# Seven products of the kernel generator go from GpSimd to VectorE, a reciprocal and two squares change place

## Chip, cores and metric

One Trainium2 chip, 8 cores, each with four of the 32 sequences; the cores share no data. The metric is device microseconds of the slowest core. Before the change the median of three runs is 241.91 us (241.39 to 241.98).

## The reference, cut to what matters

```python
def _s4d_kernel(log_dt, C, B, inv_A_real, A_imag, L):   # H = 128, N = 64, L = 1024
    dt = jnp.exp(log_dt)
    Cc = C[..., 0] + 1j * C[..., 1]          # C is the input x
    Bc = B[..., 0] + 1j * B[..., 1]
    A = -jnp.exp(inv_A_real) + 1j * A_imag
    dtA = A * dt[:, None]
    Cc = Bc[None, :, :] * Cc
    Cc = Cc * (jnp.exp(dtA) - 1.0) / A
    V = jnp.exp(dtA[:, :, None] * jnp.arange(L))
    return 2.0 * jnp.einsum('chn,hnl->chl', Cc, V).real

h = _s4d_kernel(...)                         # (32, 128, 1024)
h = h + tower(layernorm(h))                  # four layers: a scan over H, then an MLP 128-512-128
h = h + moe_lora(layernorm(h))               # base 1024x1024, router, top 2 of 8, rank 16
```

The change lies wholly in the first function. The factor B * (exp(dtA) - 1) / A is one complex number for each of the 128 x 64 pairs (h, n). Dividing by A is done as a product with the conjugate of A (the "numerators", `nu_re` and `nu_im`) and a product with 0.5 / |A|^2 (`inv2`, from the squared modulus `mod`).

## The kernel before, in words

Every core runs five engine programs side by side, ordered by semaphores. The work falls into stages.

**Seeds (0 to about 40 us).** All tiles here are 128 partitions x 128 columns unless told otherwise. SyncE issues the loads on one queue: `par[INV_A:]` (inv_A_real and log_dt), `vecs` (small constants), `par[0:INV_A]` (A_imag and B), then weights and inputs.

- VectorE computes dt, lam = -exp(inv_A_real) * dt and two exponential series (L728 to L743), the turns of the angle dt * A_imag (L775 to L789, ends with `s_turns`), and the base turns (L793 to L796, ends with `s_base`). Then it waits for ScalarE's multiples of the turns (`s_mult`) and reduces them to fractions: `turn_n[0]` (L800, L801), two groups of `turn_f` (L804, of which TensorE makes the remainders), `turn_n[1]` (L806, L807). Then come `inv2` (L810, L811, a reciprocal), the quotients (L813 to L815), the weight (L819 to L832), and products of the tables with their magnitudes (L837, four groups) and with the inputs (L845 to L851). Whole-turn reductions are all recorded at line 746, the helper's; the steps of the series at L743, the table products at L837.
- ScalarE computes exp of the clamped parameters (L516), `na` = A_imag squared (L518) and `mod` = exp(inv_A_real) squared (L520), 29 magnitudes (L526, L530: 15 and 14 exponentials), 8 + 15 + 7 multiples of the turns (L535, L540, L543), the negated means of a weight (L546), a hyperbolic tangent (L548), two sines (L550, L551), and then sines and cosines by three instructions a group (L559, L560, L562), four groups.
- GpSimd computes the seven instructions of the numerators on 128 x 128 tiles (L386 to L394: four products, a difference, a sum, and the sum of the two squares; they are called the seven products below), then some twenty instructions on 128 x 4 (L397 to L420) for the tower's recurrence, and four rounds of that recurrence, each of four instructions (L429 to L432) on 8, 16, 32 and 64 columns at most. Its queue is in order, so the 128 x 4 instructions stand behind the seven.
- TensorE sums the columns of weights (L1163, L1169), makes the remainders of the far turns (L1181, L1182), centres a weight (L1200, L1201), and finishes the recurrence (`joined`, L1211, L1212).

**Batches (about 40 to 90 us).** The heads go in 16 batches of 8. VectorE makes the two tables of a batch (`much_d`, `fine_d`: L308, L311, L868) into one of three buffers, TensorE multiplies them (L1237, L1238), ScalarE evicts (L622, L614, L616), and after every fourth batch TensorE projects a block (L1253). VectorE may start batch i when TensorE has done batch i - 3:

```python
wait(dve, s_kp, i - DB + 1)      # DB = 3
```

**Tower (about 90 to 170 us)** and **experts and output (to the end).** Both follow on the earlier stages, TensorE carries most of the time, and nothing in them is touched.

The order in each engine's queue is the order of the program text, written by hand. `step(ins)` makes an engine wait for its own instruction. The change touches `_(pool)` at L384 to L394, `_(act)` at L517 to L520, and `_(dve)` between L796 and L811.

```python
tt(base_t[:], base_t[:], base_w[:], ALU.subtract).then_inc(s_base, 1)
...
dve.wait_ge(s_const, 2)
dve.wait_ge(s_mult, 1)
step(whole_turns(tab_d[:, 1, 0], turn_n[:, 0]))
```

## Time and profile before

| | |
|---|---|
| median of three runs | 241.91 us (241.39 to 241.98) |
| the profiled execution | 241.35 us |
| span of its slowest core (core 1) | 239.6 us |
| spans of the eight cores | 238.4 to 239.6 us |
| busy: TensorE, VectorE, ScalarE, GpSimd | 87%, 84%, 54%, 36% |
| granted TensorE clock, mean of core 1 | 0.985 |

The profile is of one execution on core 1. Starts are microseconds from the start of the span. The 1.75 us between the span and the execution's time lie outside the records. The median of the runs shown is 0.56 us above the profiled execution.

### The profile page before, as it was taken

The page shows a single profiled execution, that of the slowest core. Times are in us where ns is not written, and L with a number is a line of the kernel's source. Part 1 is how long each engine was busy: PE and PEld are TensorE (multiplying, and loading weights), DVE is VectorE, ACT ScalarE, POOL GpSimd, SP SyncE. Part 2 cuts the span into 40 slices and gives each one's busy share as a digit, 9 for nine tenths or more (in the row PEclk, how much of TensorE's full clock was granted, in tenths as well). Part 3 has the DMA queues.
Part 4 walks back from the last instruction along what each step waited for, and adds up shares of the span by engine and source line. Part 5 has one row for each costly group of instructions (what it writes and reads, how often), then busy time and mean ns, then how long its engine had stood idle before and what let it go on. Part 6 is the DMA issues. An engine that isn't in the chain of part 4 may idle for free.

```text
span 239.6 us, 4440 instructions; the slowest of 8 cores (238.4 to 239.6 us)
## 1 busy us (share of the span) xinstructions
PE 208.4 (87%) x1566; PEld 177.9 (74%) x1566; DVE 201.1 (84%) x526; ACT 129.3 (54%) x324; POOL 85.5 (36%) x131
## 2 busy tenths in 40 slices
PE   0469995898989899778999999978999999999991
PEld 0443574798989897336877877867899999899891
DVE  4977999999999997899989988983879976776852
ACT  3989997599384757345767767746252210301000
POOL 3889000000000001368778878868041040230400
PEclk9999999599999999999999999999999999999999
DMA  4999980000000000000000000000000200202002
GB/s 106 306 319 315 306 306 1 0 3 0 3 0 3 3 1 4 0 0 0 3 0 1 3 0 0 4 1 0 0 3 0 88 3 0 89 3 88 0 0 88
DMA packets 5719, 12.27 MB, mean 51 GB/s; under 512 B 577, under 2 KB 3521, under 8 KB 5186
## 3 DMA queue, kind: packets, MB, share of 16 engines
q1 hardware_dynamic: 5698, 12.00, 15.6%
q8 instruction: 12, 0.20, 0.3%
q14 instruction: 9, 0.07, 0.1%
HBM read 9.90 MB, written 2.10 MB: 50 GB/s over the span
## 4 chain that ended last, share of the span: by engine, by line
PE 50%; DVE 35%; ACT 7%; issue 5%; DMA 1%; POOL 0%; DVEq 0%
PE psum L1373 6%; PE psum L1375 6%; PE psum L1374 6%; PE psum L1308 6%; PE psum L1300 6%; DVE much_d L308 5%; DVE fine_d L311 5%; PE psum L1237 3%; ACT zb L669 3%; PE psum L1253 3%; PE psum L1305 2%; PE psum L1238 2%; DVE res L889 2%; DVE tab_d L837 2%; DVE far_d L837 2%
## 5 line engine op out<-in xcount | busy, mean ns | idle before, releaser
L1237 PE MATMUL psum<-much_d,fine_d 128*64 128x64 f32 x256 | 32.9, 232 | 3.0 <-DVE much_d L868 3.0
L1373 PE MATMUL psum<-wbh,xh 128*128 128x324 f32 (+1 forms) x96 | 33.4, 348 | 0.0
L1375 PE MATMUL psum<-wbh,xl 128*128 128x324 f32 (+1 forms) x96 | 32.5, 338 | 0.0
L1374 PE MATMUL psum<-wbl,xh 128*128 128x324 f32 (+1 forms) x96 | 32.5, 338 | 0.0
L1238 PE MATMUL psum<-much_d,fine_d 128*64 128x64 f32 x256 | 32.3, 229 | 0.0
L1237 PEld LDWEIGHTS psum<-much_d,fine_d 128*64 128x64 f32 x256 | 26.5, 145 | 4.5 <-DVE much_d L868 3.8
L444 POOL TENSOR_TENSOR rsk<-rsk,powers 128x3 f32<-128x3 f32 (+1 forms) x2 | 1.4, 715 | 72.9 <-DVE rsk L882 72.9
L622 ACT ACTIVATE kt<-psum 64x256 f32<-64x256 f32 (+1 forms) x32 | 18.9, 592 | 15.6 <-PE psum L1238 15.4
L1238 PEld LDWEIGHTS psum<-much_d,fine_d 128*64 128x64 f32 x256 | 26.6, 146 | 0.0
L470 POOL TENSOR_TENSOR wbl<-wraw,wbh 128x580 fp32r<-128x580 f32 x16 | 24.8, 1550 | 0.0
L657 ACT ACTIVATE hid<-psum,vecs 128x128 f32<-128x128 f32 x64 | 18.2, 368 | 7.5 <-PE psum L1300 7.5
L1300 PE MATMUL psum<-zb,w 128*128 128x128 f32 x128 | 18.4, 287 | 3.5 <-ACT zb L669 3.5
L1169 PE MATMUL psum<-wraw,over_l 128*128 128x512 f32 (+1 forms) x48 | 19.1, 547 | 2.0 <-DMA wraw<-wcat_t 2.0
L308 DVE TENSOR_TENSOR much_d<-xw,far_d 128x512 f32<-128x512 f32 x32 | 20.6, 684 | 0.1
L1300 PEld LDWEIGHTS psum<-zb,w 128*128 128x128 f32 x128 | 15.5, 191 | 6.9 <-ACT zb L669 6.9
L311 DVE TENSOR_TENSOR fine_d<-tab_d 128x512 f32<-128x512 f32 x32 | 20.6, 684 | 0.0
L1375 PEld LDWEIGHTS psum<-wbh,xl 128*128 128x128 f32 x96 | 18.0, 188 | 1.5
L1373 PEld LDWEIGHTS psum<-wbh,xh 128*128 128x128 f32 x96 | 18.1, 189 | 1.3
L1374 PEld LDWEIGHTS psum<-wbl,xh 128*128 128x128 f32 x96 | 18.1, 188 | 1.3
L1308 PE MATMUL psum<-w,hid 128*128 128x128 f32 x128 | 18.5, 288 | 0.0
L1308 PEld LDWEIGHTS psum<-w,hid 128*128 128x128 f32 x128 | 15.5, 191 | 1.9
L505 POOL TENSOR_TENSOR rso<-rso,powers 128x1 f32<-128x1 f32 x4 | 2.6, 647 | 39.5 <-DVE rso L1094 39.5
(249 smaller groups left out, 517.7 us busy)
## 6 DMA issues: line engine op xcount, KB each, us to landing
wraw<-wcat_t SPq DMA_DIRECT2D x4, 1160.0 KB, 15.1
w<-w_t SPq DMA_DIRECT2D x2, 1024.0 KB
out<-h SPq DMA_DIRECT2D x8, 162.0 KB, 3.7
out<-h SPq DMA_DIRECT2D x4, 188.0 KB, 2.4
winm<-win_t SPq DMA_DIRECT2D x1, 512.0 KB, 6.9
woraw<-wout_t SPq DMA_DIRECT2D x1, 512.0 KB, 13.1
lbraw<-lora_b SPq DMA_DIRECT2D x1, 512.0 KB, 13.5
bbase<-bbase_in SPq DMA_DIRECT2D x1, 512.0 KB, 14.2
```

The costliest lines, as they stand in the source:

```text
L308: yield tt(dst.rearrange("p h (a c) -> p h a c", c=C), xw[:, part, t, :].unsqueeze(2).broadcast_to(wide_x), far[:, part, :, t].rearrange(" ...
L311: yield tt(dst.rearrange("p h (b a) -> p h b a", a=8), near[:, part, 0, t].unsqueeze(2).broadcast_to(wide_p), near[:, 1 - part, 1, t].unsq ...
L470: tt(wbl[:, k, n], wraw[:, k, n], wbh[:, k, n].bitcast(F32), ALU.subtract).then_inc(w_lo, 1)
L622: ins = a(dst, src, ACT.Copy)
L1169: ins = mm(psum[:, bank, 0:cols_.stop - cols_.start], over_l[:], wraw[:, k, cols_], start=(k == 0), stop=(k == A - 1))
L1237: mm(o, fine_d[:, s % DB, 0, h], much, start=True, stop=False)
L1238: ins = mm(o, fine_d[:, s % DB, 1, h], much, start=False, stop=True)
L1300: mm(psum[:, bank, at:at + H], w1[:, lay, f * P:(f + 1) * P], zb[:, u], start=True, stop=True).then_inc(t_w1, 1)
L1308: ins = mm(psum[:, STREAM[c], 0:D], hid[:, u, f], w2[:, lay, f], start=False, stop=(f == FC - 1), skip_group_check=True)
L1373: mm(dst, xh[:, u, k, :], wbh[:, k, o:o + n], start=(k == 0), stop=False)
L1374: mm(dst, xh[:, u, k, :], wbl[:, k, o:o + n], start=False, stop=False)
L1375: return mm(dst, xl[:, u, k, :], wbh[:, k, o:o + n], start=False, stop=(bank == 4 and k == A - 1))
```

## The change

GpSimd's seven instructions are issued by VectorE, right behind the base turns and ahead of its wait for the multiples. `inv2` and its reciprocal move from behind the last reduction (L807) to ahead of the wait for the last multiples. ScalarE's two squares move from ahead of the magnitudes to behind them.

```diff
-            b_ = par[:, A_IM]                       # GpSimd
-            pool.wait_ge(s_par[1], 16)
-            tt(nu_re, par[:, B_IM], b_, ALU.mult)
-            tt(nu_im, par[:, B_RE], b_, ALU.mult)
-            pool.wait_ge(s_ea, 1)
-            tt(nb, par[:, B_RE], a_, ALU.mult)
-            step(tt(nc_, par[:, B_IM], a_, ALU.mult))
-            tt(nu_re, nu_re, nb, ALU.subtract)
-            tt(nu_im, nu_im, nc_, ALU.add)
-            pool.wait_ge(s_ea, 3)
-            tt(mod, mod, na, ALU.add).then_inc(s_numer, 1)
...
             a(near_exp[:], ex, ACT.Exp).then_inc(s_ea, 1)      # ScalarE
-            act.wait_ge(s_par[1], 16)
-            a(na, par[:, A_IM], ACT.Square).then_inc(s_ea, 1)
-            act.wait_ge(s_ea, 2)
-            a(mod, a_, ACT.Square).then_inc(s_ea, 1)
...
                 ins.then_inc(s_mag, 1)
+            act.wait_ge(s_par[1], 16)
+            a(na, par[:, A_IM], ACT.Square).then_inc(s_ea, 1)
+            act.wait_ge(s_ea, 2)
+            a(mod, a_, ACT.Square).then_inc(s_ea, 1)
             act.wait_ge(s_turns, 1)
...
             tt(base_t[:], base_t[:], base_w[:], ALU.subtract).then_inc(s_base, 1)   # VectorE
 
+            b_ = par[:, A_IM]
+            tt(nu_re, par[:, B_IM], b_, ALU.mult)
+            tt(nu_im, par[:, B_RE], b_, ALU.mult)
+            tt(nb, par[:, B_RE], a_, ALU.mult)
+            step(tt(nc_, par[:, B_IM], a_, ALU.mult))
+            tt(nu_re, nu_re, nb, ALU.subtract)
+            tt(nu_im, nu_im, nc_, ALU.add)
+            dve.wait_ge(s_ea, 3)
+            tt(mod, mod, na, ALU.add).then_inc(s_numer, 1)
+
             dve.wait_ge(s_const, 2)
             dve.wait_ge(s_mult, 1)
...
                 whole_turns(far_d[:, 0, rows.start + 1:rows.stop + 1], turn_f[:, rows]).then_inc(s_whole, 1)
+            dve.wait_ge(s_numer, 1)
+            step(ts(inv2, mod, 0.5, None, ALU.mult))
+            v.reciprocal(inv2, inv2).then_inc(s_inv, 1)
             dve.wait_ge(s_mult, 4)
             step(whole_turns(tab_d[:, 0, 1], turn_n[:, 1]))
             tt(turn_n[:, 1], turn_n[:, 1], tab_d[:, 0, 1], ALU.subtract).then_inc(s_frac, 1)
 
-            dve.wait_ge(s_numer, 1)
-            step(ts(inv2, mod, 0.5, None, ALU.mult))
-            step(v.reciprocal(inv2, inv2))
+            dve.wait_ge(s_inv, 1)
             dve.wait_ge(s_vecs, 16)
             ts(inv2s, inv2, vec(SIDE), None, ALU.mult)
```

Of the kernel before, what the change touches and what calls it, by code (L numbers as in the profile page):

```python
# [12 lines left out]
ALU = mybir.AluOpType  # L13
ACT = mybir.ActivationFunctionType
# [73 lines left out]
A_IM, B_RE, B_IM, INV_A, LOG_DT, NPAR = 0, 1, 2, 3, 4, 5  # L88
# [48 lines left out]
def build_program(nc, x1, x2, params, vecs_in, bin_in, win_t, w1_t, w2_t, b2_in, wout_t, wcat_t, bbase_in,  # L137
                  lora_b, out):
    with ExitStack() as ctx:
        def sem(name):  # L140
            return ctx.enter_context(nc.semaphore(name))

        def held(stack, name, shape, dt=F32):
            return stack.enter_context(nc.sbuf_tensor(name, shape, dt))
# [38 lines left out]
        par = held(front, "par", [P, NPAR, H])  # L183
# [6 lines left out]
        nident = held(front, "nident", [P, P])  # L190
# [62 lines left out]
        s_par = [sem(f"s_par{k}") for k in range(2)]  # L253
# [13 lines left out]

        s_tab, s_tanh = sem("t_tab"), sem("t_tanh")

        s_clamp, s_ea, s_low, s_nident, s_parts, s_joined, s_turned, s_whole, s_rem, s_rest_dt = (  # L270
            sem("k_" + n) for n in ("clamp", "ea", "low", "nident", "parts", "joined", "turned", "whole", "rem", "rest_dt"))

        (t_bn, t_mv, t_xn, t_tp, t_s) = ([sem(f"t_{n}{w}") for w in "12"] for n in ("bn", "mv", "xn", "tp", "s"))
        t_ve, t_rs = sem("t_ve"), sem("t_rs")
# [15 lines left out]
        lam, psi, sh, sn, t0, t1, kk, low, turns = (col[:, i] for i in range(9))  # L290
# [4 lines left out]
        a_, dt_near, dt_ = near_exp[:, 0], near_exp[:, 1], ex[:, 1]  # L295
# [56 lines left out]
        def _(pool):  # L352
            g = nc.gpsimd
            tt = g.tensor_tensor
# [18 lines left out]
            def step(ins):  # L373

                done[0] += 1
                ins.then_inc(s_pool, 1)
                pool.wait_ge(s_pool, done[0])
# [3 lines left out]


            (r2, zero, rad, inv, cr, ci, mag, c1, c2, c3, _, _, ire, iim) = (cols[:, i] for i in range(14))
            b_ = par[:, A_IM]  # L384
            pool.wait_ge(s_par[1], 16)
            tt(nu_re, par[:, B_IM], b_, ALU.mult)  # L386
            tt(nu_im, par[:, B_RE], b_, ALU.mult)
            pool.wait_ge(s_ea, 1)
            tt(nb, par[:, B_RE], a_, ALU.mult)
            step(tt(nc_, par[:, B_IM], a_, ALU.mult))  # L390
            tt(nu_re, nu_re, nb, ALU.subtract)
            tt(nu_im, nu_im, nc_, ALU.add)
            pool.wait_ge(s_ea, 3)
            tt(mod, mod, na, ALU.add).then_inc(s_numer, 1)  # L394

            pool.wait_ge(s_vecs, 16)
            step(tt(r2, v(ZRE), v(ZRE), ALU.mult))  # L397
            step(tt(c1, v(ZIM), v(ZIM), ALU.mult))
# [111 lines left out]
        def _(act):  # L510
            a = nc.scalar.activation
# [2 lines left out]
            a(nident[:], ident[:], ACT.Copy, scale=-1.0).then_inc(s_nident, 1)  # L514
            act.wait_ge(s_clamp, 1)
            a(near_exp[:], ex, ACT.Exp).then_inc(s_ea, 1)  # L516
            act.wait_ge(s_par[1], 16)  # L517
            a(na, par[:, A_IM], ACT.Square).then_inc(s_ea, 1)  # L518
            act.wait_ge(s_ea, 2)
            a(mod, a_, ACT.Square).then_inc(s_ea, 1)  # L520

            act.wait_ge(s_lam, 1)
            act.wait_ge(s_const, 2)
# [4 lines left out]
            for half in range(2):  # L528
                for j in range(1, NEAR):
                    ins = a(mag_n[:, half, :, j], low, ACT.Exp, scale=STEPS[half] * j)  # L530
                ins.then_inc(s_mag, 1)
            act.wait_ge(s_turns, 1)
            act.wait_ge(s_vecs, 16)
            for j in range(NEAR):
# [180 lines left out]
        def _(dve):  # L715
            v = nc.vector
            tt, ts, stt = v.tensor_tensor, v.tensor_scalar, v.scalar_tensor_tensor
            done = [0]

            def step(ins):  # L720

                done[0] += 1
                ins.then_inc(s_dve, 1)
                dve.wait_ge(s_dve, done[0])
# [20 lines left out]
            def whole_turns(dst, src):  # L745
                return ts(dst, src, ROUND, -ROUND, ALU.add, ALU.add)
# [48 lines left out]
            step(whole_turns(base_w[:], base_t[:]))  # L795
            tt(base_t[:], base_t[:], base_w[:], ALU.subtract).then_inc(s_base, 1)  # L796

            dve.wait_ge(s_const, 2)
            dve.wait_ge(s_mult, 1)
            step(whole_turns(tab_d[:, 1, 0], turn_n[:, 0]))  # L800
            tt(turn_n[:, 0], turn_n[:, 0], tab_d[:, 1, 0], ALU.subtract).then_inc(s_frac, 1)  # L801
            for i, rows in enumerate(FAR_PARTS):
                dve.wait_ge(s_mult, 2 + i)
                whole_turns(far_d[:, 0, rows.start + 1:rows.stop + 1], turn_f[:, rows]).then_inc(s_whole, 1)  # L804
            dve.wait_ge(s_mult, 4)
            step(whole_turns(tab_d[:, 0, 1], turn_n[:, 1]))  # L806
            tt(turn_n[:, 1], turn_n[:, 1], tab_d[:, 0, 1], ALU.subtract).then_inc(s_frac, 1)  # L807

            dve.wait_ge(s_numer, 1)
            step(ts(inv2, mod, 0.5, None, ALU.mult))  # L810
            step(v.reciprocal(inv2, inv2))  # L811
            dve.wait_ge(s_vecs, 16)
            ts(inv2s, inv2, vec(SIDE), None, ALU.mult)  # L813
            step(tt(q_re, nu_re, inv2, ALU.mult))
# [688 lines left out]
```

## Rows read from the trace of the kernel before

**Rows 1.** The page's costliest groups: busy us, mean ns | idle us before.
```profile
L308 DVE TENSOR_TENSOR much_d<-xw,far_d 128x512 f32<-128x512 f32 x32 | 20.6, 684 | 0.1
```
**Rows 2.** Chain of work that ended last, in time: start, us, what.
```profile
14.04 2.58 ACT turn_n L535 x8
...
19.51 1.74 ACT turn_n L543 x7
```
**Rows 3.** Timeline of VectorE, 5 to 10 us: start, us, instruction, [idle before it].
```profile
5.20 0.29 DVE L743 SCALAR_TENSOR_TENSOR ex<-ex 128x128 f32<-128x128 f32 x1
...
5.66 0.29 DVE L743 SCALAR_TENSOR_TENSOR ex<-ex 128x128 f32<-128x128 f32 x1
...
6.19 0.29 DVE L743 SCALAR_TENSOR_TENSOR ex<-ex 128x128 f32<-128x128 f32 x1
6.39 0.49 DVE L737 TENSOR_SCALAR ex<-ex 128x128 int32<-128x128 f32 x1
...
9.98 0.29 DVE L772 SCALAR_TENSOR_TENSOR ex<-ex 128x128 f32<-128x128 f32 x1
```
**Rows 4.** Timeline of GpSimd, 6 to 24 us.
```profile
6.35 0.45 POOL L386 TENSOR_TENSOR wcol<-par 128x128 f32<-128x128 f32 x1 [3.38 <-DMA par<-params]
...
9.10 0.50 POOL L394 TENSOR_TENSOR wcol<-wcol 128x128 f32<-128x128 f32 x1
9.56 0.25 POOL L397 TENSOR_TENSOR cols<-vecs 128x4 f32<-128x4 f32 x1
...
16.49 0.21 POOL L429 TENSOR_TENSOR tmp_s<-turn_t 128x8 f32<-128x8 f32 x1
...
23.68 0.25 POOL L432 TENSOR_TENSOR turn_t<-tmp_s 128x32 f32<-128x32 f32 x1
```
**Rows 5.** Timeline of ScalarE, 6 to 27 us.
```profile
6.30 0.31 ACT L518 ACTIVATE wcol<-par 128x128 f32<-128x128 f32 x1 [2.73 <-DMA par<-params]
...
9.85 3.48 ACT L530 ACTIVATE mag_n<-col 128x128 f32<-128x128 f32 x14
...
25.23 1.13 ACT L562 ACTIVATE tab_d<-tab_d,vecs 128x1024 f32<-128x1024 f32 x1
```
**Rows 6.** Timeline of VectorE, 14 to 28 us.
```profile
14.83 0.44 DVE L796 TENSOR_TENSOR base_t<-base_t,base_w 128x256 f32<-128x256 f32 x1
16.73 0.69 DVE L746 TENSOR_SCALAR tab_d<-turn_n 128x1024 f32<-128x1024 f32 x1 [1.45 <-ACT turn_n L535]
...
19.54 0.65 DVE L746 TENSOR_SCALAR far_d<-turn_f 128x896 f32<-128x896 f32 x1 [0.20 <-ACT turn_f L540]
21.27 0.69 DVE L746 TENSOR_SCALAR tab_d<-turn_n 128x1024 f32<-128x1024 f32 x1 [1.08 <-ACT turn_n L543]
...
23.14 0.33 DVE L810 TENSOR_SCALAR wcol<-wcol 128x128 f32<-128x128 f32 x1
...
24.50 0.29 DVE L813 TENSOR_SCALAR wcol<-wcol,vecs 128x128 f32<-128x128 f32 x1
...
27.87 2.28 DVE L837 TENSOR_TENSOR tab_d<-tab_d,mag_n 128x2048 f32<-128x2048 f32 x1
```
**Rows 7.** Timeline of SyncE's issues, the second of them.
```profile
1.18 0.41 SPq L330 DMA_DIRECT2D vecs<-vecs_in  x1
```
**Rows 8.** DMA issues: KB, median us from issue to landing.
```profile
vecs<-vecs_in SPq DMA_DIRECT2D x1, 33.5 KB, 3.2
```
**Rows 9.** Windows of TensorE: us, busy (instructions), granted clock, DMA share, GB/s.
```profile
43.60:47.10 3.50, 3.49 (x33) 0.50 0.00 0
...
48.00:50.00 2.00, 2.00 (x28) 0.94 0.00 0
49.55:51.45 1.90, 1.90 (x10) 1.00 0.00 0
51.45:53.35 1.90, 1.90 (x33) 1.00 0.04 9
```
**Rows 10.** Timeline of VectorE at the start of its sixth batch.
```profile
56.01 1.29 DVE L308 TENSOR_TENSOR much_d<-xw,far_d 128x512 f32<-128x512 f32 x2
```

More of the change, by code:

```diff
@@ L268, in build_program @@
         s_tab, s_tanh = sem("t_tab"), sem("t_tanh")
-        s_clamp, s_ea, s_low, s_nident, s_parts, s_joined, s_turned, s_whole, s_rem, s_rest_dt = (
-            sem("k_" + n) for n in ("clamp", "ea", "low", "nident", "parts", "joined", "turned", "whole", "rem", "rest_dt"))
+        s_clamp, s_ea, s_low, s_nident, s_parts, s_joined, s_turned, s_whole, s_rem, s_rest_dt, s_inv = (
+            sem("k_" + n) for n in ("clamp", "ea", "low", "nident", "parts", "joined", "turned", "whole", "rem", "rest_dt", "inv"))
         (t_bn, t_mv, t_xn, t_tp, t_s) = ([sem(f"t_{n}{w}") for w in "12"] for n in ("bn", "mv", "xn", "tp", "s"))
```

## The prediction

> **What bounds the kernel now.** I read the costliest groups first, then the chain of work that ended last, then the timelines of VectorE, GpSimd and ScalarE over the first 40 us, last the windows of TensorE. In the batches VectorE is the bound: its 32 table products of line 308 have 0.1 us of idle time ahead of them in all [rows 1]. So whatever lets the first batch start earlier moves the batches and what hangs on them. Before the batches the chain runs through VectorE's series to the turns, at 14.04 goes over to ScalarE for its 30 multiples (8, 15 and 7), comes back to VectorE at 21.25, and stays there [rows 2, 6]. VectorE has two holes on the way, 1.45 us behind the base turns and 1.08 us ahead of the last reduction, both spent waiting for ScalarE [rows 6]. The series shows a third loss, which the change may remove: from 6.39 to 9.98 VectorE's instructions take up to twice their usual time [rows 3], and GpSimd's seven run from 6.35 to 9.60 [rows 4].
>
> **Term 1, the series without its neighbour.** Undisturbed, a pair of dependent steps, a tensor_scalar and a scalar_tensor_tensor, takes 5.66 - 5.20 = 0.46 us; two scalar_tensor_tensor take 6.19 - 5.66 = 0.53 [rows 3]. Between 6.39 and 9.98 stand two pairs of the first kind and two of the second: 2 x 0.46 + 2 x 0.53 = 1.98 us, where the trace has 3.59. The difference is 1.6 us on core 1. When GpSimd goes on with 128 x 4 instructions at 9.56 [rows 4], VectorE is at once back at 0.29 us [rows 3], while ScalarE runs its magnitudes to 13.33 [rows 5]: so the neighbour is GpSimd and not ScalarE. Other cores have their seven products a little earlier or later against the series, so I take 1.5 and leave 1.3 to 1.6 for the range. Lower end: 0, were the slow stretch not GpSimd's doing.
>
> The turns come as much earlier, and ScalarE must be free for them. Its squares and magnitudes take 13.33 - 6.30 = 7.03 us [rows 5]. They now begin with the magnitudes as soon as lam stands, before the load that the squares wait for has landed. Even starting at 5.20, when the series is already under way, they are done at 12.2, and the turns are due at 12.4. So the squares cost nothing, and VectorE's wait for them, some 3 us later, costs nothing.
>
> **Term 2, the reciprocal.** L810 and L811 occupy the path from 23.14 to 24.50, 1.36 us [rows 6]. Moved, they start when the second far reduction is through (19.54 + 0.65, less the 0.08 by which independent instructions overlap: 20.11), and need 1.36 less the last step's wait: VectorE would be ready at about 21.4 for a reduction that starts at 21.27. An overflow of 0.1. Gain 1.25, upper end 1.36. Next in line is ScalarE's first group of sines and cosines: it ends at 25.23 + 1.13 = 26.36 [rows 5] on the old scale. VectorE's table product, now at 27.87 [rows 6], would come at 26.6, so ScalarE is just not the bound, with 0.2 us to spare.
>
> **The seven on VectorE.** Independent 128 x 128 instructions start 0.20 apart (6.19 to 6.39) [rows 3]. Behind L796 (14.83 + 0.44 - 0.08 = 15.19) four products start by 15.8, the step ends at 16.1, three more follow, the last ends at 16.8. The reduction that starts at 16.73 [rows 6] slips by under 0.1, and 0.20 us of idle time ahead of the second far reduction [rows 6] takes that up. Cost nothing, as long as each product takes its 0.29 us. If this cover went, they would cost 7 x 0.21 = 1.5 us.
>
> **What GpSimd now does earlier.** It no longer stands at the load of A_imag and B; `vecs` lands about 3.2 us after an issue at 1.18 [rows 7, 8], so the 128 x 4 work begins near 4.4 in place of 9.56, 5.2 us earlier. Those instructions didn't slow VectorE. The recurrence, sixteen instructions from 16.49 to 23.68 [rows 4], then starts near 11.3 and its wide rounds (32 and 64 columns) fall at 13.2 to 15.5, just on the seven products (13.6 to 15.3 on the new scale). By columns: 1.6 us were lost beside 7 x 128 columns of GpSimd, 1.8 ns a column; the two rounds have 288 columns, 0.5 us if all of it falls on VectorE, and 0.2 of it is taken up as above. Lower bound 0. I take 0.05, near the low end, because most of such a short instruction is not data.
>
> **Sum.** 1.5 + 1.25 - 0.05 = 2.7 us against the profiled execution: 241.35 - 2.7 = 238.65. The median of the runs is 0.56 above that execution, which gives 239.2. I name 239.1.
>
> **Does it arrive?** VectorE's first batch comes 2.7 earlier, but TensorE's work ahead of it doesn't: its column sums follow the landing of a weight, so the remainders, the centring and the two joins hardly move. Its first batch, at 43.6 before [rows 9], can start no earlier than 40.9 and no later than 43.6; I take the middle, 42.2. At a granted clock of 0.50 (1.2 GHz) a batch takes about 3.4 us, at 1.00 (2.4 GHz) 1.9; the third join takes 1.9 at full clock [rows 9]. Before, the clock rose at 48. If it does so again: batches 0 and 1 done by 48.6, the join by 50.5, batch 2 by 52.4. VectorE needs that one for its sixth batch, 56.01 [rows 10] - 2.7 = 53.3. It holds with 0.9 us to spare.
>
> **Rivals.**
> - **The products collide (0.10).** On the old trace 7 GpSimd instructions cost VectorE 1.6 us, 0.23 each, whatever their share of data. Eight instructions of the two wide rounds would then cost 1.8 us, of which 0.2 is taken up and some falls outside the products: 1.3 lost, 241.35 - 2.7 + 1.3 = 239.95. For it: the seven products have two inputs each in SBUF, and GpSimd's rounds read SBUF. Against it: such a round's instruction is short, 0.25 us where the seven products took 0.45 to 0.50 [rows 4]. The Trainium skill (SBUF — State Buffer, "Who interferes with whom") has this rule: a VectorE instruction with two SBUF inputs and a GpSimd instruction that reads SBUF contend, and whoever issued first holds the shared ports for its whole instruction. By that rule, the trace agrees in the slow stretch, and the collision is the likelier the longer GpSimd's instructions are.
> - **The slow stretch is not GpSimd's (0.05).** Then only term 2 remains: 241.35 - 1.25 = 240.1. The edges at 6.35 and 9.60 speak against it.
> - **TensorE's clock, the side on which it gets slower (0.11).** The place is VectorE's wait for batch 2. TensorE now starts its batches 1.4 us earlier while VectorE is 2.7 ahead, so the same low clock costs more. The spare 0.9 us is used if the clock stays at 0.50 until 50; from there each microsecond costs about 0.45. Until about 56 the gain is gone (0.06, time 241.3, no change). If it stays through batch 3: batches 0 and 1 by 49.1, the join (3.8) by 52.9, batch 2 by 56.3, 3.0 late, batch 3 by 59.75, another 0.3: 241.35 - 2.7 + 3.3 = 242.0, slower (0.05). For it: the clock did fall to 0.50 here, after TensorE had been mostly idle. Against: it was back at 48, some 4 us after the dense work began, and that work begins earlier now.
>
> **How the numbers follow.** Forecast 0.74 (238.3 to 239.8), collision 0.10, wrong neighbour 0.05, clock 0.06 and 0.05. A measurement of this kernel can tell about 0.3% (0.7 us) from no change. Faster: 0.74 + 0.10 + 0.05 = 0.89; same 0.06; slower 0.05. The low end takes both upper bounds from the profiled execution (1.6 + 1.36 = 3.0: 238.3, and a little for the runs' spread), 238.2. The high end takes in both partial gains with the median's 0.56: 240.7.
>
> **What would show it.** In the changed profile: L737 to the last of L743 at 0.22 to 0.29 us each and the turns at about 12.4; ScalarE's magnitudes ahead of 5; VectorE's two holes gone; the quotients straight behind L807; the first table product near 25.1, the first batch near 37.6, and no wait for TensorE in the batches. A forecast that fails would show VectorE's products at 0.4 to 0.5 us beside GpSimd's rounds, a hole ahead of the first L837 (ScalarE late), or idle time ahead of the table products of the fifth to seventh batch with the clock still at 0.50.

## The result and the profile after

The changed kernel takes 239.05 us (median of four runs, 238.98 to 239.12), the kernel before 241.65 (four runs). The ratio is 0.9898, 95% interval 0.9883 to 0.9913: faster by 2.1 to 2.8 us. In a few executions, whatever the kernel, cores of one die have a granted clock near 0.82 and the time is some 20 us longer; the medians and ratios below leave them out. In the profiled execution the slowest core is core 6, its span 237.3 us; the eight spans are 236.0 to 237.3.

The top of the page of the changed kernel:

```profile
span 237.3 us, 4440 instructions; the slowest of 8 cores (236.0 to 237.3 us)
## 1 busy us (share of the span) xinstructions
PE 207.0 (87%) x1566; PEld 176.9 (75%) x1566; DVE 200.5 (84%) x533; ACT 129.4 (55%) x324; POOL 80.4 (34%) x124
```

Seven instructions went from GpSimd (131 to 124) to VectorE (526 to 533), and VectorE is yet busy for 0.6 us less than before: its stretched instructions are short again. In the changed kernel the lines of VectorE's series stand 12 lower than before (L737 is L725, L743 is L731). Here is the stretch that was slow in [rows 3], in the timeline of VectorE on core 6, start, us, instruction:

```profile
6.40 0.29 DVE L731 SCALAR_TENSOR_TENSOR ex<-ex 128x128 f32<-128x128 f32 x1
6.61 0.22 DVE L725 TENSOR_SCALAR ex<-ex 128x128 int32<-128x128 f32 x1
...
7.53 1.02 DVE L731 SCALAR_TENSOR_TENSOR ex<-ex 128x128 f32<-128x128 f32 x4
8.59 0.29 DVE L760 SCALAR_TENSOR_TENSOR ex<-ex 128x128 f32<-128x128 f32 x1
```

From L725 to L760 it takes 8.59 - 6.61 = 1.98 us, where [rows 3] has 9.98 - 6.39 = 3.59. GpSimd runs its 128 x 4 work in that time, and its recurrence from 11.34. The same core and view, 13.5 to 26 us, answers to [rows 6]:

```profile
13.55 0.43 DVE L784 TENSOR_TENSOR base_t<-base_t,base_w 128x256 f32<-128x256 f32 x1
13.89 0.34 DVE L787 TENSOR_TENSOR wcol<-par 128x128 f32<-128x128 f32 x1
...
15.19 0.39 DVE L792 TENSOR_TENSOR wcol<-wcol 128x128 f32<-128x128 f32 x1
15.50 0.28 DVE L794 TENSOR_TENSOR wcol<-wcol 128x128 f32<-128x128 f32 x1
15.71 0.74 DVE L734 TENSOR_SCALAR tab_d<-turn_n 128x1024 f32<-128x1024 f32 x1
...
19.07 0.95 DVE L805 RECIPROCAL wcol<-wcol 128x128 f32<-128x128 f32 x1
20.00 0.69 DVE L734 TENSOR_SCALAR tab_d<-turn_n 128x1024 f32<-128x1024 f32 x1
...
21.87 0.28 DVE L812 TENSOR_SCALAR wcol<-wcol,vecs 128x128 f32<-128x128 f32 x1
...
25.23 2.28 DVE L836 TENSOR_TENSOR tab_d<-tab_d,mag_n 128x2048 f32<-128x2048 f32 x1
```

No row has idle time ahead of it any more, on any of the eight cores: both holes are full, and the quotients (L812) stand right behind the last reduction. ScalarE on the same core:

```profile
4.65 3.10 ACT L510 ACTIVATE mag_f<-col 128x128 f32<-128x128 f32 x15 [0.90 <-DVE col L747]
...
12.77 2.58 ACT L523 ACTIVATE turn_n<-col,vecs 128x128 f32<-128x128 f32 x8 [1.17 <-DVE col L777]
...
18.14 1.82 ACT L531 ACTIVATE turn_n<-base_t 128x128 f32<-128x128 f32 x7
...
23.96 1.13 ACT L550 ACTIVATE tab_d<-tab_d,vecs 128x1024 f32<-128x1024 f32 x1
```

It has 1.17 us to spare when the turns come, and its last multiple ends at 19.96, just when VectorE's reduction starts at 20.00. Its first sines and cosines end at 25.09, 0.14 us before VectorE's table product.

Where the time came from is plainest in six points of the run, read from every core's own timeline and averaged over the eight cores (us from the start of the span; the spans' own ends are the last column). "Turns ready" is the end of the last instruction of the turns (L789, after: L777), "batches done" the end of VectorE's last table product, "ScalarE's last step" the start of its last activation `zf` (L686, after: L674):

| | first VectorE instruction | turns ready | first table product | first batch | batches done | ScalarE's last step of the tower | span |
|---|---|---|---|---|---|---|---|
| before | 2.98 | 14.02 | 27.82 | 40.28 | 90.44 | 177.34 | 239.18 |
| after | 3.09 | 12.77 | 25.27 | 37.73 | 87.87 | 175.11 | 236.78 |
| gain | -0.11 | 1.25 | 2.55 | 2.55 | 2.57 | 2.23 | 2.40 |

The turns gain 1.25 (1.36 from the first instruction on; the first load landed 0.11 later), the stretch from the turns to the first table product 1.30. The batches pass that on. Then 0.34 us are lost between the end of the batches and ScalarE's last step of the tower; the padding experiment below finds the place. The last 62 us end with the landing of the last output: they differ by up to 1.1 us between the cores of one execution, before and after, so a few tenths in the span say nothing.

### The profile page after: what moved, and what is told of

It reads as the page before. It is cut to its first block, busy times and chain, and to the rows that moved or that the text cites. A ratio compares the mean times of both kernels' runs of the same rounds, so it can differ in the third digit from the quotient of the medians.

```text
span 237.3 us, 4440 instructions; the slowest of 8 cores (236.0 to 237.3 us)
## 1 busy us (share of the span) xinstructions
PE 207.0 (87%) x1566; PEld 176.9 (75%) x1566; DVE 200.5 (84%) x533; ACT 129.4 (55%) x324; POOL 80.4 (34%) x124
## 4 chain that ended last, share of the span: by engine, by line
PE 65%; DVE 18%; ACT 5%; DMA 4%; issue 4%; SPq 1%; POOL 1%; DVEq 0%; POOLq 0%
PE psum L1372 7%; PE psum L1374 7%; PE psum L1373 6%; PE psum L1307 6%; PE psum L1299 6%; PE psum L1168 5%; PE psum L1236 4%; DMA wraw<-wcat_t 4%; PE psum L1237 4%; DVE much_d L308 3%; DVE fine_d L311 3%; ACT zb L657 3%; PE psum L1252 3%; PE psum L1304 2%; DVE res L888 2%
## 5 line engine op out<-in xcount | busy, mean ns | idle before, releaser
L1236 PE MATMUL psum<-much_d,fine_d 128*64 128x64 f32 x256 | 32.2, 229 | 2.7 <-DVE much_d L867 2.7
L1237 PE MATMUL psum<-much_d,fine_d 128*64 128x64 f32 x256 | 31.5, 226 | 0.0
L1236 PEld LDWEIGHTS psum<-much_d,fine_d 128*64 128x64 f32 x256 | 26.0, 142 | 4.2 <-DVE much_d L867 3.5
L1237 PEld LDWEIGHTS psum<-much_d,fine_d 128*64 128x64 f32 x256 | 26.0, 142 | 0.0
```

Of the source, the lines that this page charges most:

```text
L1236: mm(o, fine_d[:, s % DB, 0, h], much, start=True, stop=False)
L1237: ins = mm(o, fine_d[:, s % DB, 1, h], much, start=False, stop=True)
```

## The experiments

Twelve kernels ran, in three groups of four on one chip each. Differences of the medians inside a group are given in us; the 95% interval of each kernel against the kernel before is 0.3 to 0.6 us to either side. The trace's points are means over the eight cores of one execution and repeat within 0.1 us.

**The changed kernel again**, as the base of the first group.

> The changed kernel as it is, on the chip of the three that follow, as their base. Both theories: 0.990 of the kernel before, 2.4 to 2.6 us less.

239.24 us, ratio 0.9902 (0.9888 to 0.9917). Turns at 12.74, first table product at 25.24.

**The reciprocal back at its old place.**

```diff
-            dve.wait_ge(s_numer, 1)
-            step(ts(inv2, mod, 0.5, None, ALU.mult))
-            v.reciprocal(inv2, inv2).then_inc(s_inv, 1)
             dve.wait_ge(s_mult, 4)
...
+            dve.wait_ge(s_numer, 1)
+            step(ts(inv2, mod, 0.5, None, ALU.mult))
+            v.reciprocal(inv2, inv2).then_inc(s_inv, 1)
             dve.wait_ge(s_inv, 1)
```

> The halving and the reciprocal go back behind the last reduction. Theory (they were on the path, worth 1.25 us): the first table product comes 1.2 us later than in the changed kernel, and the time is 1.2 us more, about 0.995 of before. Rival (ScalarE's first sines and cosines are the real gate, so the reciprocal was hidden): at most 0.2 us more.

240.56 us (ratio 0.9955, 0.9943 to 0.9967), 1.32 more than the base. The first table product comes at 26.50, 1.26 later. The timeline of VectorE (core 7) shows the second hole open again, and the reciprocal behind the reduction:

```profile
20.10 0.69 DVE L734 TENSOR_SCALAR tab_d<-turn_n 128x1024 f32<-128x1024 f32 x1 [1.11 <-ACT turn_n L531]
...
22.22 0.95 DVE L809 RECIPROCAL wcol<-wcol 128x128 f32<-128x128 f32 x1
```

The reciprocal was on the path and its move is worth 1.3 us. The rival, that ScalarE's sines are the gate, falls.

**The squares back ahead of the magnitudes.**

```diff
             a(near_exp[:], ex, ACT.Exp).then_inc(s_ea, 1)
+            act.wait_ge(s_par[1], 16)
+            a(na, par[:, A_IM], ACT.Square).then_inc(s_ea, 1)
+            act.wait_ge(s_ea, 2)
+            a(mod, a_, ACT.Square).then_inc(s_ea, 1)
```

> ScalarE's two squares go back ahead of the magnitudes, where they wait for the load of A_imag and B. The prediction priced their place at nothing. By the ScalarE rows of before, the magnitudes then end at 13.3 while the turns stand at 12.4 to 13.0, so the multiples start 0.3 to 0.9 us late. First theory (place costs nothing): 0.0 us. Second (it is part of the gain): 0.3 to 0.9 us more than the changed kernel, 0.5 on the slow cores.

239.50 us (ratio 0.9906, 0.9892 to 0.9921), 0.26 more than the base, which is within the uncertainty; the first table product comes at 25.19, no later than the base's 25.24. ScalarE on core 0:

```profile
5.87 0.31 ACT L506 ACTIVATE wcol<-par 128x128 f32<-128x128 f32 x1 [1.90 <-DMA par<-params]
...
9.41 3.53 ACT L518 ACTIVATE mag_n<-col 128x128 f32<-128x128 f32 x14
12.94 2.58 ACT L523 ACTIVATE turn_n<-col,vecs 128x128 f32<-128x128 f32 x8
```

On this core the magnitudes end at 12.94, at the moment the turns stand (12.91). On core 5, where the load is there only at 6.05, the multiples start at 12.91 and the turns stood at 12.70: ScalarE is 0.2 us late, and the first table product comes 12.62 us behind the turns in place of 12.50. So the squares' move buys at most 0.1 us here, and a margin of 1.2 us against a later load. The 0.3 to 0.9 us of the second theory took the magnitudes' end from [rows 5], which are of core 1, the latest of the eight in the kernel before (13.33 against a mean of 12.79).

**GpSimd's work back beside the series**, as dummies.

```diff
+            pool.wait_ge(s_par[1], 16)
+            for i in range(7):
+                tt((cos_s if i < 4 else sin_s)[:, i % 4], par[:, B_RE], par[:, B_IM], ALU.mult)
```

> GpSimd again makes seven products of 128 x 128 beside VectorE's series, into a tile that nobody reads at that time; all else as changed. Theory (VectorE's slow stretch is GpSimd's doing): the series takes 1.3 to 1.6 us longer and the time is 1.3 to 1.6 us more. Rival (the slow stretch came from loads or from ScalarE): at most 0.3 us more. The GpSimd work behind the dummies comes 3 us later and costs nothing by either.

240.45 us (ratio 0.9952, 0.9940 to 0.9965), 1.21 more than the base. The turns come at 14.07, 1.33 later, from a first instruction at 2.98 (base 3.04). GpSimd and VectorE on core 7:

```profile
5.77 1.84 POOL L386 TENSOR_TENSOR cos_s<-par 128x128 f32<-128x128 f32 x4 [2.80 <-DMA par<-params]
7.56 1.38 POOL L386 TENSOR_TENSOR sin_s<-par 128x128 f32<-128x128 f32 x3
```

```profile
5.60 0.22 DVE L722 TENSOR_SCALAR ex<-ex 128x128 f32<-128x128 f32 x1
5.86 0.51 DVE L734 SCALAR_TENSOR_TENSOR ex<-ex 128x128 f32<-128x128 f32 x1
...
8.55 0.48 DVE L733 TENSOR_SCALAR ex<-ex 128x128 f32<-128x128 f32 x1
```

VectorE is slow exactly from GpSimd's first product to its last. Nothing else of the kernel was touched, and from VectorE's first instruction to the turns it is 11.09 us again (11.04 before, 9.70 in the base). This shows the cause of the whole of term 1: the neighbour, not the loads and not ScalarE. At the end of the batches the dummies cost 1.41 us. At ScalarE's last step of the tower it is 1.09, since the longer queue also takes away the 0.34 us lost on the way, as the padding below does; the time's 1.21 lies between.

**The products alone**, with the reciprocal and the squares at their old places (both diffs above together).

> Only the seven products move to VectorE; the reciprocal goes back behind the last reduction and the squares ahead of the magnitudes. Theory: the whole of term 1 and nothing else, 1.2 to 1.5 us less than before (0.995), turns at 12.6 to 13.0, first table product near 26.5. Rival (the products need the other two edits to be hidden): within 0.5 us of before.

240.23 us (ratio 0.9949, 0.9933 to 0.9965), 1.24 less than before in its group. Turns at 12.71, first table product at 26.46. The move of the seven by itself brings 1.36 us at the first table product and 1.03 at ScalarE's last step of the tower, since this kernel too loses the 0.34 on the way; the time's 1.24 lies between. The reciprocal's move is worth another 1.3: the two add up.

**Memsets in place of the dummies.**

```diff
+            pool.wait_ge(s_par[1], 16)
+            for i in range(8):
+                g.memset((cos_s if i < 4 else sin_s)[:, i % 4], 0.0)
```

> Beside VectorE's series GpSimd writes eight 128 x 128 tiles with memset, which read nothing, in place of the dummies' products. Theory by the Trainium skill's rule (two-input VectorE instructions contend with GpSimd's reads alone): VectorE's scalar_tensor_tensor stay at 0.29 us, at most its tensor_scalar are stretched, the turns come at most 0.3 us later than in the changed kernel. Rival (any GpSimd work of 128 columns slows VectorE): some 0.2 us for each memset, the turns 1 us or more later.

238.83 us (three runs; ratio 0.9892, 0.9868 to 0.9917). The turns come at 12.75, as in the changed kernel. GpSimd and VectorE on core 5:

```profile
5.24 0.78 POOL L386 MEMSET cos_s<- 128x128 f32 x4 [2.26 <-DMA par<-params]
5.96 0.64 POOL L386 MEMSET sin_s<- 128x128 f32 x4
```

```profile
5.39 0.29 DVE L734 SCALAR_TENSOR_TENSOR ex<-ex 128x128 f32<-128x128 f32 x1
5.60 0.27 DVE L722 TENSOR_SCALAR ex<-ex 128x128 f32<-128x128 f32 x1
5.90 0.29 DVE L734 SCALAR_TENSOR_TENSOR ex<-ex 128x128 f32<-128x128 f32 x1
6.11 0.28 DVE L725 SCALAR_TENSOR_TENSOR ex<-ex,col 128x128 f32<-128x128 f32 x1
```

Beside GpSimd's writes the scalar_tensor_tensor keep their 0.29 us, one tensor_scalar takes 0.27 in place of 0.22. The eight memsets cover 1.4 us and not 3.2 as the dummies do, so the test is shorter, but the first dummy alone stretched an instruction to 0.51. The Trainium skill (SBUF — State Buffer, "Who interferes with whom") says that a VectorE instruction with two SBUF inputs contends with a GpSimd instruction that reads SBUF and not with one that only writes it. By that rule, this trace and the one of the dummies agree for the two-input instructions. Beside the dummies VectorE's one-input tensor_scalar were stretched too, from 0.22 to 0.47 and 0.48 us; no experiment here takes the two kinds apart.

**The recurrence kept away from the seven products.**

```diff
+            pool.wait_ge(s_frac, 1)
             for n in ON_POOL:
                 last = rotation(n)
```

> GpSimd's recurrence waits until VectorE has done its first reduction, so that it doesn't run beside the seven products. In the changed kernel those take 1.8 us in place of 1.6. Theory (the slip is taken up by the idle time behind it): the products take 1.6 us, the time changes by less than 0.1 us. Collision rival: 0.3 us less or more.

238.55 us (ratio 0.9880, 0.9859 to 0.9900). VectorE on core 1:

```profile
13.66 0.29 DVE L788 TENSOR_TENSOR wcol<-par 128x128 f32<-128x128 f32 x1
...
15.29 0.69 DVE L735 TENSOR_SCALAR tab_d<-turn_n 128x1024 f32<-128x1024 f32 x1
...
18.11 0.63 DVE L735 TENSOR_SCALAR far_d<-turn_f 128x896 f32<-128x896 f32 x1 [0.27 <-ACT turn_f L529]
```

The seven products and the way to the first reduction now take 15.29 - 13.66 = 1.63 us, where core 6 above had 15.71 - 13.89 = 1.82 (means of the eight cores 1.61, and 1.79 in the base): the collision exists and costs 0.2 us. The 0.2 comes back as idle time ahead of the second far reduction, where VectorE waits for ScalarE. From the turns to the first table product it is 12.58 against 12.50, so nothing of the 0.2 reaches the path; the 0.08 more lies behind the last reduction (5.32 us to the table product in place of 5.24), where the rounds now run. The turns themselves come 0.17 earlier than in the base (12.57 against 12.74), 0.08 of it from an earlier first instruction; the rest would be the narrow rounds no longer beside the end of the series, which one execution doesn't show beyond doubt. The time is lower than the base's, and a part of that has another cause, which the next two kernels find.

**Padding in GpSimd's queue.** Between the batches and the tower 0.34 us were lost. The place is GpSimd's first power of the tower, whose input VectorE gives. Before, GpSimd and VectorE (core 1), then after (core 6, of which the lines are 12 and 1 lower):

```profile
99.46 0.15 DVE L981 TENSOR_SCALAR ve<-mv 128x1 f32<-128x1 f32 x1
99.79 0.55 POOL L488 TENSOR_TENSOR rs<-ve,powers 128x1 f32<-128x1 f32 x1 [1.48 <-DVE ve L981]
100.42 0.35 DVE L959 TENSOR_SCALAR xn<-res,mv,rs 128x128 f32<-128x128 f32 x1
```

```profile
96.80 0.15 DVE L980 TENSOR_SCALAR ve<-mv 128x1 f32<-128x1 f32 x1
97.48 0.55 POOL L476 TENSOR_TENSOR rs<-ve,powers 128x1 f32<-128x1 f32 x1 [1.83 <-DVE ve L980]
98.08 0.35 DVE L958 TENSOR_SCALAR xn<-res,mv,rs 128x128 f32<-128x128 f32 x1 [0.35 <-POOL rs L476]
```

The power starts 0.33 us behind its input's start before and 0.68 after, and VectorE then waits 0.35.

```diff
+            for i in range(7):
+                g.memset(cos_s[:, 0, i:i + 1], 0.0)
+            for _ in range(4):
+                pool.wait_ge(s_const, 1)
```

> Seven memsets of one column and four waits already met stand in GpSimd's queue where the seven products stood before. In the changed kernel GpSimd's first power of the tower starts 0.7 us behind its input where it was 0.3 before, and ScalarE's first activation of the tower has gained only 2.2 us where the batches gained 2.5. Theory (that start depends on how many instructions stand ahead in GpSimd's queue): the delay is 0.3 again, and the time 0.3 to 0.4 us less than the changed kernel. Rival (it depends on when the tower starts): no change.

238.65 us (ratio 0.9890, 0.9872 to 0.9909). The power starts 0.33 behind its input; from the end of the batches to ScalarE's last step it is 86.89 us, as before (86.91), against 87.24 in the changed kernel.

**One wait alone.**

```diff
+            pool.wait_ge(s_const, 1)
             pool.wait_ge(s_vecs, 16)
```

> One wait that is already met is put into GpSimd's queue ahead of its 128 x 4 work; nothing else changes. Theory (the place of GpSimd's first power of the tower in the instruction stream delays it): the power starts 0.3 us behind its input again and ScalarE's first activation of the tower comes 0.3 to 0.4 us earlier against the batches' end. Rival (the padding's seven memsets, or their time, did it): the 0.7 us stay.

238.51 us (four runs; ratio 0.9878, 0.9858 to 0.9897), 3.0 less than before. GpSimd on core 4:

```profile
97.25 0.56 POOL L477 TENSOR_TENSOR rs<-ve,powers 128x1 f32<-128x1 f32 x1 [1.47 <-DVE ve L981]
```

1.47 us of idle time ahead of it in place of 1.83, and 86.92 us for the same stretch. All kernels that have GpSimd's queue of the changed kernel (the changed one, reciprocal back, squares first, products alone, products twice, first batch thrice) have 1.82 or 1.83 there; all six that have at least one instruction or wait more on it (dummies, memsets, padding, recurrence late, one wait, late and lean), and the kernel before, have 1.47 or 1.48, whenever their tower starts. So it is the place in GpSimd's program, not the time and not the padding's work. The trace shows no instruction, wait or load of data in that gap. It does show a load of instructions close behind it. Of the DMA queues, core 6 of the changed kernel, 92 to 104 us:

```profile
q14 instruction: 1, 0.01, 0.2%
```

In all seven kernels of the first kind (the changed kernel's second profile is the seventh) and on all eight cores one such load of 8 KB starts 0.62 to 0.91 us behind the start of the power. In the seven of the second kind none starts there on any core; they have three of these loads between 10 and 30 us where the first kind has two. So the delay goes with a load of instructions that has moved to this place. Since the load starts behind the delayed power and not ahead of it, no run shows that it is the cause, and which engine's program it brings is not in the record. The Trainium skill (Runtime: NRT & Kernel Launch, "Instruction fetch mechanics") describes how an engine loads its program in blocks ahead of use; the loads above agree with that, but that a block's boundary causes the delay stays open.

**TensorE late in the batches.** The first batch is multiplied three times over (same values).

```diff
-                for h in range(GH):
+                for h in list(range(GH)) * (3 if s == 0 else 1):
```

> TensorE makes the first batch's products three times over (same values), 64 instructions more before it is released. It measures how much TensorE may be late in the batches. By the changed kernel's trace the first batch ends near 45.4 and VectorE asks for it at 47.2, 1.8 us later. If the repeats run at the upper clock they take 3.7 us: VectorE waits 1.9 us once and the time is 1.9 us more. If TensorE stays at the lower clock, 6.8 us: 5 us more. If TensorE had no bearing on the batches: no change.

240.87 us (ratio 0.9976, 0.9966 to 0.9987), 1.8 more than the changed kernel by the two ratios. VectorE on the slowest core, core 6, and TensorE's windows there (us, busy, granted clock, DMA):

```profile
49.12 1.29 DVE L308 TENSOR_TENSOR much_d<-xw,far_d 128x512 f32<-128x512 f32 x2 [2.10 <-PE psum L1237]
```

```profile
42.00:44.00 2.00, 2.00 (x22) 0.50 0.00 0
44.00:46.00 2.00, 2.00 (x27) 0.65 0.00 0
46.00:48.00 2.00, 2.00 (x38) 1.00 0.00 0
```

VectorE waits once, 1.0 us on four cores and 1.4 to 2.3 on the others, the most where the clock came back last (2.33 on core 1, whose clock is at 0.50 until 46); the mean is 1.45. The expectation for repeats at the upper clock (1.9) is close to the 1.8 partly by luck: the repeats ran in part at 0.50, as the windows show. It is the mechanism of the clock rival: TensorE's lateness is felt at VectorE's fourth batch, and the longer it stays at 0.50 the more. In the changed kernel itself the wait doesn't occur: its group of the 32 table products has 0.1 us of idle time ahead of it, as in [rows 1].

**The products twice.** Seven more of the same size ahead of the seven.

```diff
+            for i in range(7):
+                tt((cos_s if i < 4 else sin_s)[:, i % 4], par[:, B_RE], par[:, B_IM], ALU.mult)
             b_ = par[:, A_IM]
             tt(nu_re, par[:, B_IM], b_, ALU.mult)
```

> VectorE makes seven more products of the same size in the same hole, into a tile that nobody reads at that time. Theory (the hole of 1.45 us just holds the seven): the second seven are uncovered, 1.4 to 1.6 us more than the changed kernel, less at most 0.2. Rival (ScalarE's multiples are the gate until the last reduction, so VectorE has more room): under 0.8 us more.

240.15 us (ratio 0.9946, 0.9929 to 0.9963), 1.1 more than the changed kernel by the ratios. The first table product comes at 26.50, 1.25 later. Between the two expectations: the first reduction comes 1.50 later, the last 1.33, the first table product 1.25. The 0.25 goes in steps of 0.06 and 0.07 where VectorE's instructions stand closer than in the changed kernel, as at the two far reductions (on core 7 1.29 us together there, 1.22 here). So beside the seven the hole has room for about one product more.

**A leaner version.** The recurrence waits; both squares carry the factor sqrt(0.5), so that the halving on VectorE goes; the multiple with factor 0 is made from a constant ahead of the turns.

```diff
+            pool.wait_ge(s_frac, 1)                 # GpSimd
             for n in ON_POOL:
...
-            a(na, par[:, A_IM], ACT.Square).then_inc(s_ea, 1)
+            a(na, par[:, A_IM], ACT.Square, scale=0.5 ** 0.5).then_inc(s_ea, 1)
...
-            a(mod, a_, ACT.Square).then_inc(s_ea, 1)
+            a(mod, a_, ACT.Square, scale=0.5 ** 0.5).then_inc(s_ea, 1)
+            act.wait_ge(s_vecs, 16)
+            a(turn_n[:, 0, :, 0], ident[:], ACT.Identity, bias=vec(PHASE), scale=0.0)
...
-            for j in range(NEAR):
+            for j in range(1, NEAR):
...
-            step(ts(inv2, mod, 0.5, None, ALU.mult))
-            v.reciprocal(inv2, inv2).then_inc(s_inv, 1)
+            v.reciprocal(inv2, mod).then_inc(s_inv, 1)
```

> The recurrence waits as in recurrence_late; ScalarE's squares carry the factor 0.5, so VectorE's halving is gone; the multiple with factor 0 of the turns is made before the turns are there, so ScalarE has 7 and not 8 of the first group. Both VectorE and ScalarE have 0.2 to 0.3 us less between the turns and the first table product: 0.2 us less than recurrence_late, 0.987 of before. Rival (another wait binds there): same as recurrence_late, 0.988.

238.76 us (ratio 0.9886, 0.9869 to 0.9902). From the turns to the first table product it takes 12.29 us in place of 12.58, and the batches end at 87.49 in place of 87.77: the step is there in the trace. In the time it is not: 238.76 against 238.51 for the kernel with one wait in the same group. The landing of the last output differs by more than this from core to core. Inconclusive as a version. One wait more in GpSimd's queue is the simplest version that is lower than both kernels (0.9878); against the changed kernel the intervals overlap, and it is the trace's 0.34 us that speaks for it.

## Why the prediction was right, point by point

- **The sum and its place.** Forecast 239.1 us by a gain of 2.7, measured 239.05 and 2.6 by the medians (interval 2.1 to 2.8). The two terms on VectorE are where they were said to be, and each was shown by taking it back alone. That 239.1 and 239.05 lie so close is luck: the gain in the profiled execution was taken 0.5 us too large and the step from there to the median 0.6 us too large, as the last point shows.
- **Term 1**, forecast 1.5: the series is 1.36 shorter, mean of eight cores, and the turns come 1.25 earlier, since the first load landed 0.11 later. Core 1, from which the 1.6 was worked out, lost most of the eight, and its own series is 1.50 shorter. The dummies show the cause.
- **Term 2**, forecast 1.25: 1.30, and 1.26 when taken back. ScalarE's first sines stayed behind as said, by 0.14 us (0.2 forecast).
- **The seven on VectorE** cost nothing, as forecast; their cover is nearly used up, as the second seven show (1.25 of their 1.50 us are on the path).
- **The collision** with the recurrence, taken at 0.05 of 0 to 0.5: the products take 0.2 us longer, and nothing of it reaches the first table product. The rival's 1.3 us didn't come: its mechanism is there, its price per short instruction is a fraction of 0.23 us.
- **The squares** cost nothing at their new place, and would cost at most 0.1 us at the old.
- **"Does it arrive?"** Up to the end of the batches it did, 2.57 of 2.55. This step missed twice. It had nothing on GpSimd's queue past the recurrence, and there 0.35 us were lost at the tower's first power, by its place in GpSimd's program, as one wait more ahead of it shows. And it mis-sized TensorE's margin: TensorE's first batch started at 41.55 in the mean of the cores (41.07 on core 6), not at 42.2, and the clock was back by 46 on all eight, as the windows of core 6 show:

```profile
40.00:42.00 2.00, 2.00 (x17) 0.60 0.00 0
42.00:44.00 2.00, 2.00 (x23) 0.54 0.00 0
44.00:46.00 2.00, 2.00 (x38) 1.00 0.00 0
```

  Batch 2 was done at 50.2 there and VectorE asked for it at 53.35: 3.2 us to spare (1.9 on core 3, the least of the eight), not 0.9. Nor is batch 2 the tightest place: VectorE's fourth batch needs batch 0, which on core 3 was done at 45.5 and asked for at 47.2, 1.7 us later. By these traces the clock rival had less of a chance than the 0.11 given.
- **Against the profiled execution.** The sum gave 238.65 from 241.35; the profiled execution of the changed kernel took 239.12, a gain of 2.2 and not 2.7. That is the 0.35 lost on GpSimd and term 1's smaller size. The step to the median of the runs was in turn too large: 0.56 was added, and the changed kernel's median lies 0.07 below its profiled execution. The 0.47 missing from the gain and the 0.63 too much in the step nearly cancel.

## What to carry to other kernels

Look for stretches in which an engine's own instructions are longer than their kind elsewhere in the same trace, and for who is active exactly then: seven products whose result VectorE needed only 13 us later cost it 1.4 us by running beside it. A hole in front of a wait can take just as much work as it is long, so fill it with what stands behind the wait on the path (the reciprocal), and count what remains of the cover. When instructions leave a queue, look at the later ones of that queue too.

## What the runs showed of the hardware that was not expected

- GpSimd's first power of the tower starts 0.68 us behind its input, or 0.33, by whether one more wait, already met, stands ahead in its queue. All kernels of this study fall without exception into the two kinds, and in the first kind alone an 8 KB load of instructions starts 0.6 to 0.9 us behind the power.
- Eight memsets of 128 x 128 on GpSimd left VectorE's two-input instructions at 0.28 and 0.29 us, seven products of the same size stretched them to 0.43 to 0.56.
- With its four rounds, sixteen instructions of 4 to 64 columns, GpSimd slowed VectorE's seven products by 0.2 us in all. Where VectorE was in 1024-wide work, it was GpSimd's instruction that got longer: in the kernel with the late recurrence its product of 32 columns took 1.30 us beside VectorE's 1.23 us subtraction, which kept its length (core 1):

```profile
20.60 1.30 POOL L418 TENSOR_TENSOR tmp_s<-turn_t 128x32 f32<-128x32 f32 x1
```

```profile
20.57 1.23 DVE L809 TENSOR_TENSOR turn_n<-turn_n,tab_d 128x1024 f32<-128x1024 f32 x1
```
